# A conv, attention and gated-block kernel: TensorE's order in attention written out, one VectorE operation in place of the score copies, token 0 and weight products placed earlier

### Which function is being tuned?

```python
# attention under a mask
mask = _sparse_mask(S, spike_bool)
scores = jnp.einsum('bid,bjd->bij', Q, K) * scale
scores = jnp.where(mask[None, :, :], scores, -jnp.inf)
w = jnp.nan_to_num(jax.nn.softmax(scores, axis=-1), nan=0.0)
out = jnp.einsum('bij,bjd->bid', w, V)
return out @ Wo + bo

# one of the 33 steps
op = jnp.argmax(h[0, 0, :NOPS])
q = h @ p['wq'][op]; k = h @ p['wk'][op]; v = h @ p['wv'][op]
attn = jax.nn.softmax(jnp.einsum('bqd,bkd->bqk', q, k) * scale, axis=-1)
y = jnp.einsum('bqk,bkd->bqd', attn, v) @ p['wo'][op]
h = jnp.where(p['am'][op], y, h)
z = jax.nn.relu(h @ p['w1'][op] + p['b1'][op]) @ p['w2'][op] + p['b2'][op]
h = jnp.where(p['fm'][op], z, h)
```

### Which lines change?

- The steps' attention no longer copies the scores on ACT. DVE takes scores from PSUM with the same operation as the masked attention, with a tile of zeros as mask, and POOL subtracts in the same way as there.
- PE's order is written out. A turn comes before the next group's scores; a group's sums come before its weighting, with a turn between them; the third and fourth groups are weighed after the last turn. Two of the step's value products stand between turns, and all its value copies are ACT's. The step's first products rotate over four banks.
- The last group's sums in a step have a bank of their own and a semaphore of their own; the reciprocal waits for these alone.
- Token 0's hidden column is computed between turns 13 and 14, its row right after the turns; the weight products of the next step come before the last two output groups, and their copies before DVE's finish. The second half of the hidden layer comes before the first two output groups.
- In the masked attention the bias of the values comes in by a PE product instead of by eight POOL additions, the transposes of the residual come before the wait for the spikes, 12 spare matmuls stand where 6 stood, and POOL adds both its residuals after its last subtraction. DVE gives output 2 before it picks the first operation.

```diff
+        STEPPRE = ("q0", "q1", "v0", "q2", "v1", "q3", "v2", "v3")
+        PREBANK = (6, 7, 6, 4, 7, 5, 6, 7)
...
-                    vg = v[:, h, g * GB:(g + 1) * GB, :]
-                    nc.gpsimd.tensor_tensor(vg, vg, rep(bvo[:, :], GB), ALU.add).then_inc(s_vb, 1)
...
-            attention_pool(pool, True, residuals)
+            attention_pool(pool, lambda b: None)
+            residual(0)
+            residual(1)
...
+        def sums_bank(t, g):
+            return bank[5] if g == NG - 1 and t is not st else bank[YBANKS[g % 2]]
...
-        def attention_pe(pe, base, t, k0, keys, ahead, masked):
-
-            ahead()
-            for g in range(NG):
-                if g + 1 < NG:
-                    wait(pe, s_nm if masked else s_cp, base, GB * (g + 1) - (0 if masked else B))
-                    scores_pe(pe, range(GB * (g + 1), GB * (g + 2)), keys)
-                for q in range(GB):
-                    turn_pe(pe, base, GB * g + q)
-                    if q == 1 and g:
-                        weigh_pe(pe, base, t, k0, g - 1)
+        def attention_pe(pe, at, t, k0, keys, between):
+
+            def turn(b):
+                turn_pe(pe, at, b)
+
+            def scores(g):
+                wait(pe, s_nm, at.samples, GB * g)
+                scores_pe(pe, range(GB * g, GB * (g + 1)), keys)
+
+            def sums(g):
+                sums_pe(pe, at, t, k0, g)
+
+            turn(0)
+            scores(1)
+            turn(1)
+            turn(2)
+            between(2)
+            turn(3)
+            turn(4)
+            between(4)
+            scores(2)
+            turn(5)
+            turn(6)
+            sums(0)
+            turn(7)
+            weigh_pe(pe, 0)
+            turn(8)
+            scores(3)
+            turn(9)
+            turn(10)
+            sums(1)
+            turn(11)
+            weigh_pe(pe, 1)
+            turn(12)
+            turn(13)
+            between(13)
+            turn(14)
+            turn(15)
...
+                if biased:
+                    pe.matmul(t.bank(k)[:, 0:S], onesr[:, :], rep(bvo[0:1, :], NH * GB), start=True, stop=False)
...
+                for h in range(NH):
+                    transposed_pe(pe, K_RES + h, tok, h)
                 pe.wait_ge(s_spk, 1)
                 st.fill_wait(pe, K_CNT)
                 pe.matmul(st.bank(K_CNT)[:, 0:S], onesb[:, :], spk[:, :], start=True, stop=True).then_inc(s_task, 1)
-                for h in range(NH):
-                    transposed_pe(pe, K_RES + h, tok, h)
-                spare(bank[5], 6)
+                spare(bank[5], 12)
...
-            attention_pe(pe, 0, st, K_ATT, kt, before_spikes, True)
+            before_spikes()
+            attention_pe(pe, FIRST, st, K_ATT, kt, lambda b: None)
+            sums_pe(pe, FIRST, st, K_ATT, 2)
+            weigh_pe(pe, 2)
             first_token0()
...
-                    def ahead():
-
-                        product_pe(pe, t, 0, bda[:, :], hT[:, 0, :], S)
-                        product_pe(pe, t, 1, bda[:, :], hT[:, 1, :], S)
-                        t.drained(pe, 1)
-                        scores_pe(pe, (0, 1, 2, 3), hT)
-                        product_pe(pe, t, 2, bda[:, :], hT[:, 2, :], S)
-                        product_pe(pe, t, 3, bda[:, :], hT[:, 3, :], S)
-                        for g in range(NG):
-                            values(t, NG + g, hT, g, bdv[:, :])
-
-                    attention_pe(pe, att, t, len(LPRE), hT, ahead, False)
...
+                    def between(b):
+                        if b == 2:
+                            value(2)
+                        elif b == 4:
+                            value(3)
+                        else:
+                            pe.wait_ge(s_w1z, r)
+                            wait(pe, s_nm, at.samples, B)
+                            t.drained(pe, len(LPRE) + 1)
+                            token0(STEP0)
+
+                    query(0)
+                    query(1)
+                    t.drained(pe, 1)
+                    scores_pe(pe, (0, 1, 2, 3), hT)
+                    value(0)
+                    query(2)
+                    value(1)
+                    query(3)
+                    t.drained(pe, STEPPRE.index("q3") + 1)
+                    attention_pe(pe, at, t, len(LPRE), hT, between)
                 with pe.If(kind == 3):
                     b = pe.snap(reg_step, min_val=0, max_val=NSTEPS - 1)
                     t = Tasks(LATTF, pe.snap(reg_task), pe.snap(reg_da), pe.snap(reg_dd))
-                    att = pe.snap(reg_att)
-                    pe.wait_ge(s_w1z, r)
-                    wait(pe, s_P, att, B - 1)
+                    at = rounds(pe, reg_rounds)
+                    token0_row(STEP0)
+                    sums_pe(pe, at, t, len(LPRE), 2)
+                    weigh_pe(pe, 2)
                     t.drained(pe, K_HF - 1)
-                    token0(r)
-                    hidden(r, 0)
-                    token0_row()
-                    weigh_pe(pe, att, t, len(LPRE), NG - 1)
+                    hidden(r, 0, range(GB), (0, GB - 1))
+                    sums_pe(pe, at, t, len(LPRE), NG - 1)
+                    weigh_pe(pe, NG - 1)
+                    next_step(pe, b, reg_r, reg_op, reg_code)
                     k = K_HF + GB + 1
-                    t.drained(pe, k - 1)
-                    outputs(t, k, (0, 1))
                     t.drained(pe, k)
-                    hidden(r, 1)
-                    next_step(pe, b, reg_r, reg_op, reg_code)
-                    t.drained(pe, k + 2 + GB)
-                    outputs(t, k + 2 + GB, (2, 3))
-                    weight_products()
+                    hidden(r, 1, range(GB), None)
+                    outputs(t, k + GB, (0, 1))
+                    t.drained(pe, k + 2)
+                    weight_products(STEPP)
+                    t.drained(pe, k + GB)
+                    outputs(t, k + GB + 2, (2, 3))
                     count_tasks(LATTF, True)
...
-            def copy_scores(b):
-
-                wait(act, s_S, base, b + 1)
-                if b >= NSH:
-                    wait(act, s_T, base, b - NSH + 1)
-                nc.scalar.activation(flat(sh[b % NSH]), bank[b % 4][:, :], ACT.Copy).then_inc(s_cp, 1)
-
-            if not masked:
-                for b in range(4):
-                    copy_scores(b)
-                    if b < len(meanwhile):
-                        meanwhile[b]()
-                for m in meanwhile[4:]:
-                    m()
+        def attention_act(act, at, after):
+
             for b in range(B):
-                if not masked and b + 4 < B:
-                    copy_scores(b + 4)
-                wait(act, s_T, base, b + 1)
-                nc.scalar.activation(flat(probT[b]), bank[4 + b % 2][:, :], ACT.Exp).then_inc(s_P, 1)
+                wait(act, s_T, at.samples, b + 1)
+                nc.scalar.activation(flat(probT[b]), bank[4 + b % 2][:, :], ACT.Exp).then_inc(s_prob, 1)
+                after(b)
...
+                    query(0)
+                    query(1)
+                    value(0)
+                    query(2)
+                    value(1)
+                    query(3)
+                    attention_act(act, rounds(act, reg_rounds), after)
+                    next_round(act, reg_rounds)
...
-                    token0(r)
                     hidden(t, K_HF, 0, range(GB))
-                    outputs(t, k, (0, 1))
-                    hidden(t, k + 2, 1)
-                    outputs(t, k + 2 + GB, (2,))
+                    hidden(t, k, 1)
+                    outputs(t, k + GB, (0, 1))
+                    outputs(t, k + GB + 2, (2,))
...
+                    rows = dve.snap(reg_rows)
+                    if b >= NSH:
+                        wait(dve, s_T, rows, 1 - NSH)
+                    wait(dve, s_S, rows, 1)
+                    dve.reg_alu(reg_rows, reg_rows, 1, ALU.add)
+                for ih in range(NH):
+                    m = nc.vector.tensor_tensor_reduce(sh[b % NSH][:, ih, :], bank[b % 4][:, ih * S:(ih + 1) * S],
+                                                       mask(ih), -1.0, -FLOOR, ALU.add, ALU.min, nmax[:, b, ih:ih + 1])
                 m.then_inc(s_nm, 1)
...
+                link(nc.vector.reciprocal(sinv[:, g, :], sums_bank(t, g)[:, S:2 * S]))
...
-                    pick_op(r)
-                    normed_output(t, K_HF + GB, NG - 1, hT).then_inc(s_dd, 1)
+                    at = rounds(dve, reg_rounds)
+                    pick_op(r, STEP0)
+                    normed_output(at, t, len(LPRE) + 2, 2, hT).then_inc(s_dd, 1)
+                    normed_output(at, t, K_HF + GB, NG - 1, hT).then_inc(s_dd, 1)
                     k = K_HF + GB + 1
-                    hidden(t, k + 2, 1)
+                    hidden(t, k, 1)
                     next_step(dve, b, reg_r, reg_op, reg_code)
-                    finish(t, k + 2 + GB)
+                    weight_diagonals(STEPP)
```

(99 more changed lines are left out.)

194 lines of the change are left out of this document (97 added, 97 removed).

### What did one profiled run look like?

The page is one execution under the profiler, slowest core; times in us unless marked ns, Lnnn a source line. Parts: engine busy times, 40 slices in busy tenths (PEclk is TensorE's granted clock), DMA queues, the critical chain, the costliest instruction groups (busy, mean ns, idle before and its releaser), DMA issues.

```text
span 187.2 us, 4295 instructions
## 1 busy us (share of the span) xinstructions
PE 154.1 (82%) x1422; PEld 94.5 (50%) x1423; DVE 110.9 (59%) x258; ACT 90.0 (48%) x180; POOL 63.1 (34%) x157
## 2 busy tenths in 40 slices
PE   7999988699519899996999876988956986898842
PEld 5878653335305656564543554655514555565410
DVE  1461589619968689477417275587663165496673
ACT  3554412327502433474316358685651448775751
POOL 2770000100905796502200075747000076755000
PEclk9999999969985999999555999999997599999996
DMA  5999100000000000000000000000010000000003
GB/s 143 339 173 160 28 4 1 2 0 0 7 0 0 2 3 0 0 9 21 0 0 14 18 0 3 0 3 2 0 30 2 0 0 0 0 0 0 0 0 112
DMA packets 4170, 5.03 MB, mean 27 GB/s; under 512 B 633, under 2 KB 3513, under 8 KB 4154
## 3 DMA queue, kind: packets, MB, share of 16 engines
q1 hardware_dynamic: 4010, 4.57, 11.1%
q10 hardware_dynamic: 144, 0.25, 0.4%
HBM read 2.73 MB, written 0.53 MB: 17 GB/s over the span
## 4 chain that ended last, share of the span: by engine, by line
PE 52%; DVE 24%; ACT 8%; issue 7%; POOL 3%; DVEq 2%; DMA 1%; SPq 1%; ACTq 0%; POOLq 0%
PE bank L576 7%; PE bank L558 6%; DVE sinv L1332 6%; PE bank L590 5%; PE bank L644 5%; PE bank L596 4%; ACT shifted L958 4%; DVE mem L1285 4%; PE bank L842 4%; PE bank L663 3%; PE bank L541 3%; PE bank L629 2%; PE bank L624 2%; PE bank L786 2%; POOL shifted L461 2%
## 5 line engine op out<-in xcount | busy, mean ns | idle before, releaser
L461 POOL TENSOR_SCALAR shifted<-shifted,nmax 128x256 f32<-128x256 f32 x96 | 44.7, 484 | 42.7 <-DVE nmax L1327 33.1
L971 ACT ACTIVATE big<-bank 128x512 f32<-128x512 f32 x48 | 27.6, 602 | 21.3 <-PE bank L576 21.3
L1327 DVE TENSOR_REDUCE nmax<-shifted 128x2 f32<-128x512 f32 x32 | 21.5, 684 | 22.8 <-ACT shifted L958 22.5
L576 PE MATMUL bank<-ident,shifted 128*128 128x128 f32 x192 | 26.9, 280 | 3.4 <-ACT big L971 2.7
L576 PEld LDWEIGHTS bank<-ident,shifted 128*128 128x128 f32 x192 | 20.5, 141 | 12.4 <-issue 8.3
L958 ACT ACTIVATE shifted<-bank 128x512 f32<-128x512 f32 x32 | 19.3, 604 | 9.7 <-PE bank L558 9.7
L1332 DVE RECIPROCAL sinv<-bank 128x256 f32<-128x256 f32 x12 | 21.0, 1751 | 3.1 <-PE bank L596 3.1
L1323 DVE CUSTOM_DVE_ANT_0 shifted<-bank,negm 128x256 f32<-128x256 f32 x32 | 11.3, 420 | 3.1 <-PE bank L558 3.0
L1108 ACT ACTIVATE big<-bank,wfs 128x512 f32<-128x512 f32 x16 | 9.9, 686 | 6.6 <-PE bank L842 6.6
L590 PE MATMUL bank<-big,v 128*32 128x256 f32 x192 | 12.9, 385 | 0.0
L596 PE MATMUL bank<-big,onesc 128*32 128x256 f32 x192 | 12.7, 381 | 0.0
(11 more groups left out here) (170 smaller groups left out, 223.6 us busy)
## 6 DMA issues: line engine op xcount, KB each, us to landing
big<-filt SPq DMA_DIRECT2D x8, 192.0 KB, 6.8
xrev<-xrev_dram SPq DMA_DIRECT2D x1, 512.0 KB, 5.0
xin<-xtok_dram SPq DMA_DIRECT2D x1, 512.0 KB, 5.2
out_dram<-outT SPq DMA_DIRECT2D x2, 256.0 KB, 2.2
maskc<-maskc_dram SPq DMA_DIRECT2D x1, 256.0 KB, 5.3
kx<-kx_dram ACTq DMA_DIRECT2D x1, 248.0 KB, 3.0
wf<-wf_dram SPq DMA_DIRECT2D x3, 81.0 KB, 2.8
wx<-wx_dram SPq DMA_DIRECT2D x1, 216.0 KB, 3.8
```

Of the source, the lines that this page charges most:

```text
L461: last = nc.gpsimd.tensor_scalar(sh[b % NSH][:, ih, :], sh[b % NSH][:, ih, :], -1.0 if masked else 1.0, nmax[:, b, ih:ih + 1], ALU.mult, A ...
L576: mm = pe.transpose(bank[4 + b % 2][:, jh * S + ih * P:jh * S + (ih + 1) * P], sh[b % NSH][:, ih, jh * P:(jh + 1) * P], ident)
L971: nc.scalar.activation(flat(probT[b]), bank[4 + b % 2][:, :], ACT.Exp).then_inc(s_P, 1)
L1327: m = nc.vector.tensor_reduce(nmax[:, b, :], sh[b % NSH][:, :, :], AX.X, ALU.max, negate=True)
```

### What were the times without the change?

| | |
|---|---|
| median of 3 executions | 188.16 us (186.61 to 189.0) |
| the profiled execution's own time | 189.25 us, span 187.2 us |
| PE busy | 154.1 us, 82% of the span |
| DVE busy | 110.9 us, 59% |
| ACT busy | 90.0 us, 48% |
| POOL busy | 63.1 us, 34% |
| ACT exponential, 128x512 (L971) | x48, mean 602 ns |
| DVE mask and maximum, 128x256 (L1323) | x32, mean 420 ns |
| DVE reciprocal of the sums, 128x256 (L1332) | x12, mean 1751 ns |
| chain that ended last | PE 52%, DVE 24%, ACT 8%, issue 7%, POOL 3% |

### What did the forecast say?

Once the ScalarE copy left the steps' chain, TensorE or GpSimd (15.5 us for sixteen samples) would pace the stage. 2 x (6.4 - 0.7) + 1.7 + 1 - 0.3 = 13.8 us off 188.2: 174.5 us, likely 170.5 to 179.5.

### Faster or slower?

New time over old: 0.9334, so faster.

The changed kernel took 176.27 us (174.9 to 180.28, 4 executions) against 187.66 us, a ratio of 0.9334 with a 95% interval of 0.926 to 0.9407: 11.4 us less. Executions of one kernel differ by up to 9 us here, those in which TensorE stays longer at its lower clock being the slower ones, and every ratio in this text compares the quicker executions of both kernels. The profiled execution took 180.28 us at a mean granted clock of 0.919, the quickest 174.9 us at 0.955. On another chip the same kernel took 175.69 us against 186.36 us, ratio 0.9418 (0.9377 to 0.9459).

What follows compares the result with a forecast made beforehand.

Steps and rivals of the forecast that it cites:

- the score copies: Step attentions: a 604 ns copy and 684 ns maximum go; two 420 ns VectorE operations come, about 0.7 us a sample.
- The steps' turns end 6.4 us sooner, in each step: Both step attentions: first turn 3.2 us after scores begin, turns about 17 us, ending near 126 instead of 132.4 us.
- The tail is 0.7 us longer a step: After each step's turns: third weighting and its output lengthen the tail, last group's reciprocal starts sooner; net charge 0.7 us.
- The weight products' move takes 1.7 us off the path between steps: Between the steps: the 11.5 us from the turns' end to the next query product lose 1.7 us.
- The masked attention about cancels: Masked attention and the twelve warming matmuls: gains and losses about cancel, nothing in the sum.
- A higher clock between the steps, 1 us: Second step's query product, 2.05 us for four at TensorE's lower clock: a shorter gap brings back 1 us.
- the stores: Path of the last stores at the end: 0.3 us, counted against the gain in the sum.
- The stall that I named as the strongest way to the other side: TensorE's order stalls behind GpSimd or a late bank; with longer tails and register waits, 190 us; slower: 0.02.

### Why was the prediction right, and where its terms were off?

The forecast was 174.5 us (170.5 to 179.5), faster; 176.27 us was measured. The main cause is the one it named: the score copies. With the score copies and the separate maximum put back alone, the changed kernel took 182.86 us instead of 175.69; with them alone taken out of the kernel before, it took 180.41 us instead of 186.36. So 5.9 to 7.2 of some 11 us come from replacing a ScalarE copy and a VectorE reduction by one VectorE operation on the scores in PSUM.

The terms are read best where both kernels stay at TensorE's upper clock level from the masked attention's first turn to the last step's tail, each with a few spare matmuls in TensorE's waits (183.09 and 171.94 us). The moments of these two profiles, in us from the start:

| moment | before, spares | after, spares | lead |
|---|---|---|---|
| spikes ready to be written (VectorE) | 55.33 | 54.34 | 1.0 |
| first turn of the masked attention | 62.11 | 58.12 | 4.0 |
| end of its turns | 80.54 | 76.13 | 4.4 |
| feed-forward step, hidden layer | 93.85 | 92.07 | 1.8 |
| first step, query product | 101.40 | 99.61 | 1.8 |
| its first turn | 109.61 | 104.42 | 5.2 |
| end of its turns | 129.09 | 121.79 | 7.3 |
| second step, query product | 140.56 | 133.72 | 6.8 |
| its first turn | 148.75 | 138.54 | 10.2 |
| end of its turns | 168.22 | 155.90 | 12.3 |
| end of the span | 181.6 | 171.0 | 10.6 |

- **The steps' turns end 6.4 us sooner, in each step.** Right in kind, a little large: 5.5 us (lead 1.8 to 7.3 and 6.8 to 12.3), 3.4 in the opening and 2.1 in the turns. I put the first turn 3.2 us after the scores begin and the turns at 17 us; the first turn came 3.6 us after (100.78 to 104.42) and they took 17.4. TensorE, not GpSimd, paces the turns: its idle time between them is a few tenths. The two parts have different causes. Taking the copies alone out of the kernel before shortened the turns by 2.0 us and the opening by 0.8. The rest of the opening is the written order's, with a turn ahead of the next scores and two value products between turns: with the old order in the changed kernel the first turn came 7.0 us after the query product instead of 4.8.
- **The tail is 0.7 us longer a step.** Too small at the end: the first step's tail lost 0.5 us (with the weight products' move in it), the last one 1.7. The third weighting behind the turns does it in part, since the third output and its 1.76 us reciprocal then stand before the fourth; with it put back among the steps' turns the tail was 0.9 us shorter and the turns 1.8 us longer. It also goes with slower stores of the result: 3.1 us from issue to landing with spares and 3.5 without, against 2.2 in the kernel before, and 2.3 in the changed kernel with the third weighting back. The bank and the semaphore of the last group's sums, and the place of token 0, were not tried alone.
- **The weight products' move takes 1.7 us off the path between steps.** Not by this path. With the products and their copies put back last, the time from the turns' end to the next query product was 12.10 us instead of 11.94. TensorE stands 1.1 to 1.2 us there in both, once put down to VectorE's copy and once to issue, that is, to nothing that the profile shows; its own loop instructions are the likely cause. A wait named after VectorE had a second one of the same length under it. The whole kernel did take 177.97 us with the products last, 2.3 us more, with TensorE longer at its lower clock; why is open.
- **The masked attention about cancels.** It gained 4.4 us by the end of its turns, and gave 2.6 back in its tail: a net 1.8 that the forecast did not have. Two causes of gain were overlooked. GpSimd's eight additions ran beside VectorE's scans and slowed them from 0.68 to 0.82 us; without them the spikes come 1.0 us sooner. And TensorE, with the bias products and the transposes before the spikes, mostly enters the masked attention at the upper clock: twelve spare matmuls took 2.76 us, where after a wait of 5.26 us eleven took 4.90. With the additions put back the kernel took 178.91 us, about 3 us more. The tail gave time back because the third weighting, put behind the last turn, held VectorE idle for 2.34 us and put token 0 behind one more output.
- **A higher clock between the steps, 1 us.** Not a gain that can be counted on. The query products of the second step took 1.12 us in one profile and 1.99 in the other, of the same kernel. At a nearly equal clock the change is worth 11.2 us, about as much as measured without the spares (11.4 and, on another chip, 10.7), so the clock neither made nor hid the result.

The sum held in part by luck. Against the 10.6 us of the last row, the forecast of 13.8 us had 1.8 us too much in the turns' end, 2.2 in the tails, the stores and the weight products, and 1.0 in the clock; the 1.8 us of the masked attention, which it put at nothing, made up for a third of that. The stall that I named as the strongest way to the other side, GpSimd or a late bank holding up the written order, did not come. Nor was that order the source of much: it saves 2.6 us of each step up to the end of the turns, gives back 0.9 us of the first and 1.8 of the last behind it and 1.1 us or more around the masked attention, and as a whole is worth under 1 us (176.1 us in the two quickest executions with the old order, 175.1 to 175.7 us with the written one).

### What carries over to other kernels?

When a pass through a second engine only moves data from PSUM so that a third can reduce it, let the third read PSUM and write the moved copy itself; here that was most of the gain (5.9 us alone, 7.2 us within the whole change). A reordering can win in one stage what it loses in the next: judge it between two moments that enclose both. A late weighting suits a place where nothing short waits for its result: behind the masked attention it held up token 0 and the choice of the next operation. Before counting the move of an operation as a gain, look for a second wait of the same length, an engine's own loop and register work above all; and look at what the engine stands idle for, since a few spare matmuls in its waits were worth 3.8 us of the median here, in either kernel, though they did not keep the clock up in every execution.

### What did the runs show of the hardware?

VectorE's scan on 16 partitions took 0.68 us alone and 0.82 us beside GpSimd's additions, and its 0.28 us comparison 0.37 us. The Trainium skill, page "SBUF — State Buffer", section "Who interferes with whom", says that a VectorE operation with two SBUF inputs contends with a GpSimd operation that reads SBUF, over ports that one of them holds exclusively. The trace agrees that the two contend, but an addition lasts about 0.6 us and the scan lost 0.14, much less than a whole one; for the size of the loss the measurement decides. The comparison has one input and lost 0.09 us.

TensorE's granted clock fell from 1.00 to 0.50 (2.4 to 1.2 GHz) after a stretch in which it was busy for 5.37 of 8 us, and stayed at 1.00 after one of 7.21 of 8 us. The Trainium skill, page "TensorE: Matmul & The Clock Gate", section "What's actually happening", puts it so that activity releases the throttle; these two stretches agree. Another execution with spare matmuls does not show it: it was busy for 7.96 of the 8 us, and 3 us later its clock fell to 0.50 all the same. The same changed kernel spanned 173.1 and 181.9 us at mean clocks of 0.955 and 0.901.

The first part, the same in both kernels up to the scans' input, ended at about 40.6 us in some profiles and 38.6 us in others; the cause was not looked for. Single executions of two kernels can differ by 2 us for that alone.
